# Second attention of a two-layer block: near bias added by VectorE in PSUM, key tiles taken in pairs

**Trace summary.** The page is one execution under the profiler, slowest core; times in us unless marked ns, Lnnn a source line. Parts: engine busy times, 40 slices in busy tenths (PEclk is TensorE's granted clock), DMA queues, the critical chain, the costliest instruction groups (busy, mean ns, idle before and its releaser), DMA issues. The chain is left out here.

```text
span 5927.2 us, 68658 instructions
## 1 busy us (share of the span) xinstructions
PE 4250.1 (72%) x23621; PEld 1970.4 (33%) x23621; DVE 3226.7 (54%) x6686; ACT 2252.5 (38%) x2943; POOL 2126.9 (36%) x1076
## 2 busy tenths in 40 slices
PE   4326776747677277778577686769588988888896
PEld 2213464525556121112111123322233433333333
DVE  4314696736969366677467683210355555555541
ACT  1014444453544144647254464214133333333332
POOL 0021111201011333436244354010166666666676
PEclk9666798867989567878577798779599999999998
DMA  4621211302021323320331311330200000000001
GB/s 172 228 108 39 75 55 66 121 32 82 19 97 61 127 73 87 84 69 10 97 97 39 95 30 36 144 114 15 64 6 10 30 10 8 31 8 10 8 3 63
DMA packets 224013, 373.71 MB, mean 63 GB/s; under 512 B 35648, under 2 KB 165452, under 8 KB 212684
## 3 DMA queue, kind: packets, MB, share of 16 engines
q1 hardware_dynamic: 197068, 239.34, 13.4%
q0 software_dynamic: 24128, 129.62, 6.0%
q10 hardware_dynamic: 2496, 0.59, 0.0%
HBM read 233.10 MB, written 135.80 MB: 62 GB/s over the span
## 5 line engine op out<-in xcount | busy, mean ns | idle before, releaser
L1787 POOL TENSOR_TENSOR a_total<-a_total,a_probs 128x2048 f32<-128x2048 f32 x224 | 1014.0, 4527 | 452.9 <-ACT a_probs L1829 449.7
L1979 DVE TENSOR_REDUCE a_part_max<-a_max_ps 128x2 f32<-128x1024 f32 x512 | 627.8, 1226 | 685.9 <-PE a_max_ps L1874 363.2
L1079 POOL TENSOR_TENSOR a_probs<-a_probs,a_FFT 128x1024 f32<-128x1024 f32 (+1 forms) x320 | 653.8, 2044 | 933.6 <-ACT a_probs L1144 932.9
L1829 ACT ACTIVATE a_probs<-a_t_ps 128x1024 f32<-128x1024 f32 x512 | 521.2, 1023 | 990.5 <-PE a_t_ps L1899 582.8
L1278 DVE CUSTOM_DVE_ANT_0 a_trash<-a_max_ps,a_FF 128x512 f32<-128x512 f32 (+3 forms) x1280 | 733.2, 607 | 209.3 <-PE a_max_ps L1183 179.1
L1183 PE MATMUL a_max_ps<-a_kg,a_qg 96*128 96x512 bf16 (+3 forms) x1280 | 523.7, 448 | 295.3 <-DVE a_part_max L1278 178.6
L814 PE MATMUL e_count_ps<-s_FFT,ident_bf 128*128 128x256 bf16 (+1 forms) x2976 | 429.8, 296 | 231.2 <-DVE s_FFT L883 231.2
L1874 PE MATMUL a_max_ps<-a_ks,a_qs 64*128 64x512 bf16 x3072 | 439.0, 393 | 171.5 <-DVE a_part_max L1979 133.2
L1894 PE MATMUL a_t_ps<-a_qg,a_kg 64*128 64x512 f32 x2048 | 547.0, 612 | 14.1 <-ACT a_probs L1829 14.1
L1163 ACT ACTIVATE a_probs<-a_probs 128x2048 f32<-128x2048 f32 (+1 forms) x320 | 528.0, 1651 | 26.8 <-ACT a_nmT L1136 22.7
L1204 PE MATMUL a_t_ps<-a_qg,a_kg 99*128 99x512 bf16 (+3 forms) x1280 | 413.1, 425 | 116.0 <-DMA a_qg<-a_nmT 103.1
(11 more groups left out here) (289 smaller groups left out, 6011.9 us busy)
## 6 DMA issues: line engine op xcount, KB each, us to landing
a_qg<-QS SPq DMA_DIRECT2D x32, 384.0 KB, 9.6
a_kg<-KS SPq DMA_DIRECT2D x8, 1536.0 KB, 9.5
a_vg<-V SPq DMA_DIRECT2D x12, 1024.0 KB, 14.0
a_kg<-KS SPq DMA_DIRECT2D x8, 1152.0 KB, 10.8
XT<-l_ln_xt SPq DMA_DIRECT2D x16, 512.0 KB, 2.6
p_xt<-XT POOLq DMA_DIRECT2D x16, 512.0 KB, 4.1
V<-p_v SPq DMA_DIRECT2D x8, 1024.0 KB, 6.4
QA<-p_full SPq DMA_DIRECT2D x32, 256.0 KB, 3.9
```

The costliest lines, as they stand in the source:

```text
L1079: pool.tensor_tensor(out, out, FFT[:, J:J + 1, c0:CHUNK].broadcast_to([P, 2, CHUNK - c0]), ALU.subtract).then_inc(t_added[1], 1)
L1787: pool.tensor_tensor(total[:, s % 2], before, probs[:, n % 3], ALU.add).then_inc(added, 1)
L1829: act.activation(probs[:, n % 3, hs, :], t_ps[:, hs, :], ACT.Exp).then_inc(exp_done, 1)
L1979: dve.tensor_reduce(part_max[:, p, :, t, ch], max_ps[:], AX.X, ALU.max).then_inc(max_done, 1)
```

**Old kernel.**

| | us |
|---|---|
| median of 3 runs | 5915.47 |
| lowest, highest | 5913.05, 5937.4 |
| the profiled execution's own time | 5928.8 |
| its span in the profile | 5927.2 |
| busy in the span: TensorE (PE), VectorE (DVE) | 4250.1, 3226.7 |
| busy in the span: ScalarE (ACT), GpSimd (POOL) | 2252.5, 2126.9 |

**Reference program.**

```python
dots = jnp.einsum('bhid,bhjd->bhij', q, k) * SCALE
dist = jnp.clip(seq[None, :] - seq[:, None], -MAX_POS, MAX_POS) + MAX_POS   # MAX_POS = 10
bias = conv[:, dist]                                  # conv: 8 x 21
attn = jax.nn.softmax(dots + bias[None], axis=-1)
out = jnp.einsum('bhij,bhjd->bhid', attn, v)
x = x + out @ W_out + b_out + FFN(xn)                 # FFN: U1, V1, gelu, U2, V2
```

**Patch.**

- The band matmuls go. VectorE adds the near bias to the scores in PSUM (`band` in the vector block), and ScalarE's exponential waits for it.
- The maxima units need no bias from TensorE. Where the keys are those of the queries' chunk, VectorE reads the scores and a skewed bias table (`bq`, in the space of X) in one add-and-max pass for each head; at two chunk edges it corrects nine columns first.
- Units run evenly, two to a key tile, eight of them ahead of the step before (LAG = 4).
- Key tiles go in pairs: scores of two tiles ahead, then both value products together. `probs` has four buffers.
- ScalarE copies the row sums out of PSUM; VectorE takes reciprocals in four pieces.
- `bias_operands` is merged into the FFN stage, which also adds `b_out`; X is stored to DRAM (`XD`), loaded again in the last stage, and the output is stored by chunk.

```diff
+def near(s, J):
+    lo, hi = max(J * P - BAND - (s % 4) * CHUNK, 0), min(J * P + P + BAND - (s % 4) * CHUNK, CHUNK)
+    return (lo, hi) if lo < hi else None
 def units(s, J):
-    first = lambda j: min(NU, 2 * j + j // 2)
-    return list(range(first(J), first(J + 1)))
+    first = s * NU + 2 * J + 2 * LAG + NU
+    return [(u // NU, u % NU) for u in (first, first + 1) if u < NSTEP * NU]
...
 # TensorE, a maxima unit
-for lo, hi in near:
-    m = band(lambda odd: max_ps[:, odd, :], bq, 2 * g + p, lo, hi, i0 - BAND, slice(lo - ch * CHUNK, hi - ch * CHUNK))
 # TensorE, scores
-for lo, hi in near:
-    m = band(lambda odd: t_ps[:, 2 * p + odd, :], bk, 2 * g + p, lo, hi, off, slice(lo - q0, hi - q0))
 # TensorE, the steps
-for J in range(NT):
-    more = units(s, J)
-        scores(*following, 0)
-        if len(more) > 2:
-            max_unit(s + 1, more.pop(0))
-        scores(*following, 1)
-        if more:
-            max_unit(s + 1, more.pop(0))
-    product(s, J)
-    for k in more:
-        max_unit(s + 1, k)
+for J in range(0, NT, 2):
+    more = late + units(s, J) + units(s, J + 1)
+    late = [more.pop()] if J + 1 == SUMS_AT and s > 0 and more else []
+    for ahead in (2, 3):
+        ...
+        for p in range(NP):
+            scores(*following, p)
+            if more:
+                max_unit(*more.pop(0))
+    if more:
+        max_unit(*more.pop(0))
+    product(s, J)
+    product(s, J + 1)
+    if J + 1 == SUMS_AT and s > 0:
+        sums(s - 1)
+    if J + 1 == LAST_UNIT and s + 1 < NSTEP:
+        turn_maxima(s + 1)
 # VectorE
+def band(s, J, p):
+    lo, hi = near(s, J)
+    dve.wait_ge(t_ready, (s * NT + J) * 2 + p + 1)
+    dve.tensor_tensor(t_ps[:, 2 * p:2 * p + 2, lo:hi], t_ps[:, 2 * p:2 * p + 2, lo:hi], bk[:, h:h + 2, lo - off:hi - off],
+                      ALU.add).then_inc(banded, 1)
 def max_unit(s, k):
     dve.wait_ge(max_ready, s * NU + k + 1)
+    if ch == s % 4:
+        for odd in range(2):
+            m = dve.tensor_tensor_reduce(trash[:, odd, :], max_ps[:, odd, :], bq[:, h + odd, 384 - t * P:384 - t * P + CHUNK],
+                                         1.0, -BIG, ALU.add, ALU.max, accum_out=part_max[:, p, odd, t, ch:ch + 1])
+        m.then_inc(max_done, 1)
+        return
+    side = spill(s, k)
+    if side is not None:
+        dve.tensor_tensor(max_ps[:, :, cols], max_ps[:, :, cols], corr[:, side, h:h + 2, :], ALU.add).then_inc(max_steps, 1)
     dve.tensor_reduce(part_max[:, p, :, t, ch], max_ps[:], AX.X, ALU.max).then_inc(max_done, 1)
...
 # stages
-(bias_operands, conv, EXT, BQ, BK, KX),
-(lowrank_ffn, XT1, X, U1, V1w, fb1, U2, V2, fb2),
-(relative_attention, QA1, KA1, V1, BQ, BK, KX, conv, Y1T),
-(project_out1, Y1T, X, W_out, b_out),
+(lowrank_ffn_and_bias, XT1, X, U1, V1w, fb1, U2, V2, fb2, b_out, conv, XD, EXT, KX),
+(relative_attention, QA1, KA1, V1, EXT, KX, conv, X, Y1T),
+(project_out1, Y1T, XD, W_out, out),
```

More of the change, by code:

```diff
@@ L1528 @@
 BW = P + 2 * BAND
[L1531 to L1622, removed]
@@ L1635, in relative_attention @@
     NU = NP * 4 * NCH
-    NV = 10
+    NV = 6
+    LAG = 4
+    LK, LQ = BW + P - 1, WIDE + P - 1
     NQ = 3
@@ L1684, in relative_attention, with spill @@
         sums_of = lambda s, J: s * (NT - 1) + max(1, J)
[L1686 to L1691, removed]
-        def units(s, J):
-            if s + 1 == NSTEP:
-                return []
-            first = lambda j: min(NU, 2 * j + j // 2)
-            return list(range(first(J), first(J + 1)))
+        def near(s, J):
+            lo, hi = max(J * P - BAND - (s % 4) * CHUNK, 0), min(J * P + P + BAND - (s % 4) * CHUNK, CHUNK)
+            return (lo, hi) if lo < hi else None
+        near_before = lambda s, J: sum(near(s, j) is not None for j in range(J))
+        banded_before = lambda s, J: NP * (sum(near_before(r, NT) for r in range(s)) + near_before(s, J))
+        def units(s, J):
+            first = s * NU + 2 * J + 2 * LAG + NU
+            return [(u // NU, u % NU) for u in (first, first + 1) if u < NSTEP * NU]
+        def spill(s, k):
+            t, ch = k // NCH % 4, k % NCH
+            return 0 if t == 0 and ch == s % 4 - 1 else 1 if t == 3 and ch == s % 4 + 1 else None
+        LAST_UNIT = NT - LAG - 1
         SUMS_AT = 1
@@ L1771, in _ @@
             for rows in (slice(ONE, ONE + 3), slice(64 + ONE, 64 + ONE + 3)):
-                pool.memset(kx[rows, :, 0:6, :], 1.0).then_inc(ones_set, 1)
+                pool.memset(kx[rows], 1.0).then_inc(ones_set, 1)
             pool.wait_ge(ones_set, 2)
@@ new lines, in _ @@
+                        act.activation(probs[:, n % 4, hs, :], t_ps[:, hs, :], ACT.Exp).then_inc(exp_done, 1)
+                    if J == SUMS_AT + 2 and s > 0:
+                        copy_sums(s - 1)
+                    if s % 4 == 2 and s // 4 + 1 < NB * NG:
+                        if J == 5:
+                            k_parts(s // 4 + 1, 0)
+                        if J == NT - 2:
+                            k_parts(s // 4 + 1, 1)
+                    if J == LAST_UNIT - 2 and s + 2 < NSTEP:
+                        q_parts(s + 2)
@@ L1838, in _ @@
+                    if J == LAST_UNIT + 1 and s + 1 < NSTEP:
+                        maxima_rows(s + 1)
+            copy_sums(NSTEP - 1)
         @block.tensor
         def _(pe):
-            def band(out, tile, p, lo, hi, off, cols):
-                for half in range(2):
-                    for odd in range(2):
-                        rows = ROWS[odd]
-                        one = (c.ident, crossed)[half != odd]
-                        m = pe.matmul(out(odd)[:, cols], one[rows, :], tile[rows, p, half, lo - off:hi - off], start=False, stop=(half == 1))
-                return m
@@ L1864, in max_unit @@
                     pe.wait_ge(max_done, s * NU + k)
-                if s > 1 and k == units(s - 1, SUMS_AT)[-1] + 1:
-                    pe.wait_ge(sums_read, s - 1)
-                last = [(1, 0)] + ([(-1, -1)] if ch == q4 else [])
-                for qp, kp in [(0, 0), (0, 1)] + last:
+                if k == 0 and s > 1:
+                    pe.wait_ge(nm_copied, s)
+                if k == 2 * (LAG + SUMS_AT) + 1 and s > 1:
+                    pe.wait_ge(sums_copied, s - 1)
+                for qp, kp in ((0, 0), (0, 1), (1, 0)):
                     for odd in range(2):
                         rows = ROWS[odd]
-                        if qp < 0:
-                            m = pe.matmul(max_ps[:, odd, :], kx[rows, 2 * g + p, 6 + t, :], hot[rows, :], start=False, stop=not near)
-                        else:
-                            m = pe.matmul(max_ps[:, odd, :], qs[rows, qp, p, queries], ks[rows, kp, p, keys], start=(qp == 0 and kp == 0),
-                                          stop=(not near and (qp, kp) == last[-1]))
-                for lo, hi in near:
-                    m = band(lambda odd: max_ps[:, odd, :], bq, 2 * g + p, lo, hi, i0 - BAND, slice(lo - ch * CHUNK, hi - ch * CHUNK))
+                        m = pe.matmul(max_ps[:, odd, :], qs[rows, s % 2, qp, p, queries], ks[rows, kp, p, keys],
+                                      start=(qp == 0 and kp == 0), stop=(qp == 1))
                 m.then_inc(max_ready, 1)
@@ L1898, in scores @@
                     rows = ROWS[odd]
-                    m = pe.matmul(t_ps[:, 2 * p + odd, :], kx[rows, 2 * g + p, variant, :], qx[rows, s % 2, p, :], start=False, stop=not near)
-                for lo, hi in near:
-                    m = band(lambda odd: t_ps[:, 2 * p + odd, :], bk, 2 * g + p, lo, hi, off, slice(lo - q0, hi - q0))
+                    m = pe.matmul(t_ps[:, 2 * p + odd, :], kx[rows, 2 * g + p, variant, :], qx[rows, s % 2, p, :], start=False, stop=True)
                 m.then_inc(t_ready, 1)
@@ L1919, in sums @@
                 if s + 2 < NSTEP:
-                    pe.wait_ge(max_done, (s + 2) * NU + units(s + 1, SUMS_AT)[-1] + 1)
+                    pe.wait_ge(max_done, (s + 2) * NU + 2 * (LAG + SUMS_AT) + 1)
                 elif s + 1 == NSTEP:
-                    pe.wait_ge(sums_read, s)
+                    pe.wait_ge(sums_copied, s)
                 for h in range(GH):
@@ L1933, in _ @@
             turn_maxima(0)
+            pe.wait_ge(nm_copied, 1)
+            for k in range(2 * LAG):
+                max_unit(1, k)
+            pe.wait_ge(kx_loaded, 2 * 16)
             pe.wait_ge(ones_set, 2)
+            pe.wait_ge(q_loaded[0], 16)
+            for J in range(2):
+                for p in range(NP):
+                    scores(0, J, p)
             for s in range(NSTEP):
                 w = s // 4
-                if s % 4 == 0:
-                    pe.wait_ge(k_loaded[w % 2], (w // 2 + 1) * 2 * 16)
@@ new lines, in _ @@
+                for J in range(0, NT, 2):
+                    more = late + units(s, J) + units(s, J + 1)
+                    late = [more.pop()] if J + 1 == SUMS_AT and s > 0 and more else []
+                    for ahead in (2, 3):
```

(197 more changed lines are left out.)

204 lines of the change are left out of this document (90 added, 114 removed).

**After the run.** Change in run time: -2.4%.

The changed kernel takes 5781.37 us (median of 4 runs, 5767.74 to 5787.13) against 5921.68 us before, timed beside it: a ratio of 0.9757, with a 95% interval from 0.9727 to 0.9786. It is faster by 2.4%, or 140 us; the prediction was 5,662 us, and its range ended at 5,755.

What follows compares the result with a forecast made beforehand. TensorE set the old pace; afterwards TensorE (72 us a step), the maxima units (69) and GpSimd (68) lie close. Attention gives 190 us, the other stages 64: 254 us off, to 5,662 us, range 5,590 to 5,755.

Steps and rivals of the forecast that it cites:

- The main cause of the gain: Attention steps: TensorE sets the pace; dropping the bias matmuls takes 15 us off a step, leaving 72 us of TensorE.
- the maxima chain, the query remainder and the spill corrections add some 7: 87 us a step, 12 us less: Attention steps: these small VectorE chains add some 7 us to 80 us of key-tile pairs; 175 us over 14.75 steps.
- A pair of key tiles takes 10 us: Attention steps: with products in pairs one unit gap of four grows to about 3.5 us; a step's pairs take 80 us.
- The band additions mostly fit between reductions: Attention steps: VectorE's additions of the near bias to the scores mostly fit between its maxima reductions; no separate size given.
- The 20 us for the eight units ahead: Attention before its first step: eight more maxima units ahead cost 20 us.
- The last stage: Stage after attention: of its 67 us, GpSimd's 17.5 us addition goes.
- The bias stage and the FFN: Merged stages: 42 of the bias stage's 53 us go under the FFN, plus 5 us of the FFN's own.
- The last steps, without units: End of attention: the last 1.25 steps, without maxima units, gain about 33 us at GpSimd's pace.
- The slower way: Attention steps: more gaps drop the granted clock from 0.98 to about 0.73, a step takes 112 us, 6,030 us total; slower 0.04.

**Why the prediction was wrong.**

The direction was right; the size was not. The forecast took 254 us off, from 5,915 to 5,662 us. The profiled spans differ by 152 us, the medians by 140 (5921.7 to 5781.4 us).

**The main cause of the gain is right: TensorE lost the bias matmuls.** It set the pace of the steps, and its busy time there fell from 1,406 to 1,251 us. That is 9.7 us a step, to 78 us and not to the 72 of the forecast, which had put these matmuls at 15 us; by the timeline they held TensorE for about 12, and what is left runs in part at a lower clock. The 16 steps of the attention became 115 us shorter, the bias stage hidden under the FFN gave 36, the shorter last stage 22, and the eight more units ahead of the first step took 20 back. With the matmuls alone removed from the old kernel it got 81 us faster, 4.5 us of it in each full step; how the rest of the change shares in the 6.8 us that a step lost was not taken apart.

**The step that failed: "the maxima chain, the query remainder and the spill corrections add some 7: 87 us a step, 12 us less".** A full step fell from 100.5 to 93.7 us, 6.8 less (the forecast counted from 98.7, the mean of all 16 steps with the short last ones in it). Eight pairs of 10.3 us are 82.4, and what comes on top averaged 11.3 and not 7. The largest piece is the hand-over of the next step's maxima. TensorE stands still for some 4 us at it and then works at a granted clock of 0.57 for a while, so that the pair with the hand-over takes 14.75 us and the next 12.82: 7 us a step by itself. The forecast put one sum on the chain without a row for it, and had in it no wait of TensorE or ScalarE for the chain, and none of the chain for another engine.

**Two causes stood behind this wait, and the first hid the second.** The first is ScalarE's order: its copy of the maxima comes ahead of an exponential whose scores are ready, and TensorE needs that exponential. The second is GpSimd: while one of its sums runs, VectorE's additions of two SBUF tiles, and its small casts, do not go on. With the copy moved one key tile later, the first wait went and the second came (0.29 us of additions became 4.13): 5774 us, no gain to speak of. With GpSimd's sum held back as well until the chain was through, the kernel took 5694 us, a step 88.4 us. That run shows the cause: 80 us lay in the hand-over. Its step is within 1.4 us of the forecast step, but not by the forecast's terms: of the 6 us on top of its eight pairs, 1.6 are the hand-over's. The sum held back with the copy left in its place was not run; there the additions took 0.29 us already, so that the trace shows nothing for it to free. The Trainium skill, "SBUF — State Buffer", section "Who interferes with whom", says that a VectorE instruction with two SBUF inputs contends with a GpSimd instruction that reads SBUF, that a copy or cast that uses both ports contends with GpSimd, and that whichever begins first has the shared ports for its whole length. The traces agree: two additions of 128x32 took 4.13 us together and a cast of 128x16 took 4.50, ending 0.14 and 0.04 us after GpSimd's sum, and they took 0.29 us and 0.17 us where no sum ran.

**It was not peculiar to the new order.** The old kernel had the second wait in one step of four already (a cast held for 4.45 us, TensorE idle for 4.93). With its bias matmuls merely left out, it gained 4.5 us of a step where they had held TensorE for about 12: with TensorE quicker, GpSimd's sums lay over the maxima chain in every step, and TensorE waited 5.4 us at each hand-over. Held back there too, the sums freed another 82 us, and the step came to 91.0 us.

**"A pair of key tiles takes 10 us": nearly.** It takes 10.3: three unit gaps of 2.14 to 2.22 us set by VectorE's reduction and one of 3.8 us set by TensorE. With the products taken apart again it took 10.2 us, and the kernel 5779.5 us, the same time as paired: the pairing itself neither gives nor costs.

**"The band additions mostly fit between reductions": not quite.** Without VectorE's near work a step took 91.3 us and the kernel 5735 us, so the near bias on VectorE costs 2.6 us a step. It is a smaller loss than the hand-over.

**The terms beside the steps.** The 20 us for the eight units ahead came out (126.5 to 146.5 us), by luck in part: the eight took some 25 us, the first unit came 31.6 us into the stage and not 22.0, and the other 32, without bias matmuls, took some 9 us less. The last stage gave 21.9 us where 17.5 were counted. The bias stage and the FFN gave 35.6 where 47 were counted: the FFN, which now also stores X, became 6 us longer and not 5 shorter. The last steps, without units, were to gain 33 us; with 6.8 us for each of 14.75 steps, 14 of the 115 us are left for them.

**The slower way did not come about.** The clock did fall, but only in places, behind the hand-over and in the steps that prepare new keys: 0.95 in the mean over the steps, against 0.98 before.

Of the mean step's 11.3 us beyond the eight pairs 7 are the hand-over's, and the run that took its waits away got 5.3 of them back. Some 2 us are the unit moved behind the row sums, and the rest lies in the one step of four that prepares new keys, where VectorE's key remainder, held by GpSimd's sums, took 4.7 and 5.6 us and not 2.3. These two are read from the timeline alone; no run changed them.

**What to carry to other kernels.**

Where a chain of small instructions hands over between stages or steps, cost it by what it waits for, not by its durations: look whether another engine holds a port, and whether an engine in program order has ready work standing behind the hand-over. If taking one wait away changes nothing, look for the wait that took its place before giving the theory up; here the second wait came only when the first was gone, and with both gone 80 us came. An engine with slack, such as GpSimd with 68 us of sums in a 94 us step, can be made to begin a little later to keep out of the way.
